# Routed network: the last product of a tile one tile later, behind the first product of another tile

## The edit

The last product of a tile runs in the even unit two units later than before, directly behind the first product (before, it stood behind the expert products of the even unit). The final addition, the transposes, the copy and the store are moved by a tile as well; their places within a unit stay. The slot of the result and the counts of the waits are shifted accordingly, and the drain has two more units.

```diff
--- before.py
+++ after.py
@@ -1717,21 +1717,22 @@
     R.final, R.turned, R.result = (sem("ffn_" + n) for n in ("final", "turned", "result"))
     b1, b2, b3, b_final, b_turned = m.bank[0:2], m.bank[2:4], m.bank[4:6], m.bank[6], m.bank[7]
     UNITS = HALF * TILES
+    LAST = 5
 
     def over_units(eng, unit):
 
 
-        for u in range(2 * RING):
+        for u in range(3 * RING):
             unit(u // 2, u % RING)
-        with eng.Fori(2, TILES // 2) as v:
+        with eng.Fori(3, TILES // 2) as v:
             for q in range(RING):
                 unit(v * 2 + q // 2, q)
-        for u in range(UNITS, UNITS + RING):
+        for u in range(UNITS, UNITS + LAST + 1):
             unit(u // 2, u % RING)
 
     def one_by_one(unit):
 
-        for u in range(UNITS + RING):
+        for u in range(UNITS + LAST + 1):
             unit(u // 2, u % RING)
 
     def runs(u, stage):
@@ -1751,6 +1752,13 @@
                         last = pe.matmul(b1[p][:, :], m.wt[half, W_FIN0 + p, :], m.y[half, bass.ds(t * NT, NT)],
                                          start=True, stop=True)
                     last.then_inc(R.mm1, 1)
+                if par == 0 and runs(u, 6):
+                    at_least(pe, R.relu3, u - 4)
+                    at_least(pe, R.final, t - 3)
+                    for p in range(HALF):
+                        last = pe.matmul(b_final[64 * p:64 * p + 64, :], m.wt[:, W_FOUT, 0:FEAT],
+                                         act3[:, (q + 2 + p) % RING], start=True, stop=True)
+                    last.then_inc(R.mm4, 1)
                 for st, src, dst, ready, free, done in (
                         (1, act1[:, 1 - par], b2, R.relu1, R.relu2, R.mm2),
                         (2, act2[:, par], b3, R.relu2, R.relu3, R.mm3)):
@@ -1764,16 +1772,9 @@
                             last = pe.matmul(dst[(q - st) % 2][:, c], expert[:, st - 1, (q - st) % RING, s, 0:HID],
                                              src[:, c], start=True, stop=True)
                         last.then_inc(done, 1)
-                if par == 0 and runs(u, 4):
-                    at_least(pe, R.relu3, u - 2)
+                if par == 1 and runs(u, 7):
                     at_least(pe, R.final, t - 2)
-                    for p in range(HALF):
-                        last = pe.matmul(b_final[64 * p:64 * p + 64, :], m.wt[:, W_FOUT, 0:FEAT],
-                                         act3[:, (q + p) % RING], start=True, stop=True)
-                    last.then_inc(R.mm4, 1)
-                if par == 1 and runs(u, 5):
-                    at_least(pe, R.final, t - 1)
-                    at_least(pe, R.result, t - 2)
+                    at_least(pe, R.result, t - 3)
                     for s in range(4):
                         last = pe.transpose(b_turned[:, 128 * s:128 * s + 128], final[:, s:NT:4],
                                             m.const[:, C_IDENT:C_IDENT + 128])
@@ -1813,20 +1814,20 @@
                         last = dve.tensor_scalar(act3[:, (q - 2) % RING, c], b3[par][:, c],
                                                  expert[:, 1, (q - 2) % RING, s, HID:HID + 1], 0.0, ALU.add, ALU.max)
                     last.then_inc(R.relu3, 1)
-                if par == 0 and runs(u, 4):
-                    at_least(dve, R.mm4, t - 1)
-                    at_least(dve, R.turned, t - 2)
+                if par == 0 and runs(u, 6):
+                    at_least(dve, R.mm4, t - 2)
+                    at_least(dve, R.turned, t - 3)
                     for s in range(2):
                         c = slice(SEG * s, SEG * s + SEG)
                         last = dve.scalar_tensor_tensor(
                             final[:, c].rearrange("p (i c) -> p c i", c=COLS),
                             b_final[:, c].rearrange("p (c i) -> p c i", i=SEG_ROWS), m.vec[:, V_BO:V_BO + 1],
-                            m.h[:, :, bass.ds((t - 2) * WIN + SEG_ROWS * s, SEG_ROWS)], ALU.add, ALU.add)
+                            m.h[:, :, bass.ds((t - 3) * WIN + SEG_ROWS * s, SEG_ROWS)], ALU.add, ALU.add)
                     last.then_inc(R.final, 1)
-                if par == 1 and runs(u, 5):
-                    slot = q // 2
-                    at_least(dve, R.turned, t - 1)
-                    at_least(dve, stored[slot], (t - 2 - slot) * 16)
+                if par == 1 and runs(u, 7):
+                    slot = 1 - q // 2
+                    at_least(dve, R.turned, t - 2)
+                    at_least(dve, stored[slot], (t - 3 - slot) * 16)
                     dve.tensor_copy(result[:, slot].rearrange("i p (s f) -> i p s f", f=FEAT),
                                     b_turned[:, :].rearrange("i (s p f) -> i p s f", p=HALF, f=FEAT)).then_inc(R.result, 1)
             over_units(dve, unit)
@@ -1851,12 +1852,12 @@
         @block.sync
         def _(sp):
             def unit(t, q):
-                if q % 2 == 1 and runs(t * 2 + 1, 5):
-                    slot = q // 2
-                    at_least(sp, R.result, t - 1)
+                if q % 2 == 1 and runs(t * 2 + 1, 7):
+                    slot = 1 - q // 2
+                    at_least(sp, R.result, t - 2)
                     stand_apart(sp, m.apart)
                     for p in range(HALF):
-                        sp.dma_start(out[bass.ds((t - 2) * NT + p * BROWS * COLS, NT), :]
+                        sp.dma_start(out[bass.ds((t - 3) * NT + p * BROWS * COLS, NT), :]
                                      .rearrange("(i s) f -> i (s f)", s=4), result[:, slot, p]).then_inc(stored[slot], 16)
             over_units(sp, unit)
             for slot in range(2):
```

## What the kernel has to compute

```
flat = x.reshape(-1, x.shape[-1])
h = relu(flat @ Wi.T + bi)                      # first product, 64 -> 128
for l in range(2):                              # two expert layers, 128 -> 128
    shared = h @ Ws[l].T + bs[l]
    routed = h @ Wr[l, e].T + br[l, e]          # e = the segment's expert
    h = relu(shared + routed + h)
out = h @ Wo.T + bo                             # last product, 128 -> 64
result = x_before_norm + out
```

## Baseline

| | |
|---|---|
| median of 3 runs | 766.24 us (765.67 to 767.07) |
| profiled execution, its own time | 766.84 us |
| span of the profiled execution | 765.0 us |
| routed network in the chain of waits | from about 653 us to the end |
| TensorE busy over the span | 709.1 us (93%) |
| TensorE busy, 664.34 to 696.27 us | 31.93 of 31.93 us, granted clock 1.00 |
| TensorE busy, 696.27 to 753.70 us | 57.43 of 57.43 us, granted clock 1.00 |
| TensorE busy, 753.70 to 765.00 us | 6.42 of 11.30 us, granted clock 0.95 |
| VectorE busy, 696.27 to 753.70 us | 31.43 us |

### Profiler output for the unedited kernel

How to read it: one execution, slowest core, us unless ns; L and a number is a source line. 1 busy time by engine, 2 the same in 40 slices (tenths; PEclk the granted TensorE clock), 3 DMA queues, 4 the chain that set the end, 5 groups by cost and what they waited for, 6 DMA issues and landing times. The chain is left out here.

```text
span 765.0 us, 22808 instructions
## 1 busy us (share of the span) xinstructions
PE 709.1 (93%) x8977; PEld 478.7 (63%) x8977; DVE 457.7 (60%) x744; ACT 448.5 (59%) x861; POOL 265.0 (35%) x284
## 2 busy tenths in 40 slices
PE   5589999999987989999999979997999798899997
PEld 3456666666654569777777869995555233466664
DVE  3589999999996561247768810002788545255555
ACT  2367777777766447433334546674888667444442
POOL 2988898998960162000000000000000077222220
PEclk9899999999999989999999989999999899799999
DMA  3022213331000351032343310000000000011111
GB/s 92 15 80 77 86 47 98 107 91 59 30 28 2 77 120 43 1 58 58 62 88 86 85 30 1 1 1 1 1 0 1 0 0 1 0 43 42 41 42 56
DMA packets 55066, 33.51 MB, mean 44 GB/s; under 512 B 25066, under 2 KB 51288, under 8 KB 55000
## 3 DMA queue, kind: packets, MB, share of 16 engines
q1 hardware_dynamic: 52086, 31.72, 15.8%
q10 hardware_dynamic: 2914, 0.84, 0.5%
HBM read 20.49 MB, written 4.72 MB: 33 GB/s over the span
## 5 line engine op out<-in xcount | busy, mean ns | idle before, releaser
L1571 ACT ACTIVATE big<-bank,dvec 128x128 f32 x256 | 93.9, 367 | 92.3 <-PE bank L1507 83.7
L1513 PE MATMUL bank<-big,wt 128*128 128x128 f32 x704 | 137.5, 278 | 1.7 <-DVE wt L411 1.7
L977 POOL CAST halves<-big 128x512 fp32r<-128x512 f32 x16 | 9.7, 609 | 323.2 <-ACT big L966 322.9
L1513 PEld LDWEIGHTS bank<-big,wt 128*128 128x128 f32 x704 | 108.2, 194 | 1.9 <-DVE wt L411 1.8
L1507 PE MATMUL bank<-big,wt 128*128 128x128 f32 x504 | 107.7, 296 | 0.0
L1507 PEld LDWEIGHTS bank<-big,wt 128*128 128x128 f32 x504 | 79.2, 192 | 31.7 <-issue 25.7
L775 ACT ACTIVATE big<-bank 128x1024 f32<-128x1024 f32 x64 | 65.5, 1024 | 40.7 <-PE bank L604 40.7
L704 DVE TENSOR_REDUCE big<-bank 128x16 f32<-128x1024 f32 x64 | 77.9, 1218 | 9.1 <-PE bank L591 8.8
L591 PE MATMUL bank<-big 32*64 32x256 f32 x1024 | 71.4, 394 | 11.4 <-POOL big L828 6.8
L707 DVE TENSOR_TENSOR big<-bank,big 128x1024 f32<-128x1024 f32 x64 | 78.4, 1224 | 3.9
L1764 PEld LDWEIGHTS bank<-big 128*128 128x128 f32 x256 | 47.0, 194 | 31.9 <-ACT big L1791 13.7
(11 more groups left out here) (170 smaller groups left out, 1325.0 us busy)
## 6 DMA issues: line engine op xcount, KB each, us to landing
big<-spread_mix SPq DMA_DIRECT2D x16, 512.0 KB, 6.0
big<-big SPq DMA_DIRECT2D x56, 128.0 KB, 2.0
big<-in_x SPq DMA_DIRECT2D x32, 128.0 KB, 2.4
big<-spread_in SPq DMA_DIRECT2D x16, 256.0 KB, 5.8
out<-big SPq DMA_DIRECT2D x32, 128.0 KB, 1.7
experts<-in_L_ffn_Wr SPq DMA_DIRECT2D x4, 512.0 KB, 4.4
const<-in_consts ACTq DMA_DIRECT2D x1, 450.0 KB, 4.1
spread_in<-wt ACTq DMA_DIRECT2D x8, 32.0 KB, 4.0
```

Source lines behind the costliest of these rows:

```text
L1513: pe.matmul(self.bank[g][par], self.w_b[g], x, start=True, stop=False)
L1571: act.activation(self.state_at(k, g), self.bank[g][par], self.m.ACT.Tanh, bias=self.bias).then_inc(ready[g], 1)
```

## A guess before measuring

The prediction took TensorE alone to set the end in the routed network, about 6.39 us per tile. It summed 766.2 + 5.2 (13 tiles) + 2.7 (drain) = 774.1 us and predicted 774.0 us, range 771.0 to 776.5.

## Timing with the edit

Slower: a run takes 1.0% more time than it did.

| | before | changed |
|---|---|---|
| median of 6 runs | 767.40 us (765.67 to 769.21) | 775.85 us (773.45 to 776.42) |
| profiled execution, its own time | 766.84 us | 774.28 us |
| span of the profiled execution | 765.0 us | 772.5 us |

The ratio of the changed kernel to the one before is 1.0105, 95% interval 1.0084 to 1.0126: slower by about 8 us. The two spans differ by 7.5 us. The three times behind the 766.24 us of the page before are among the six of this table, whose median is 767.40 us.

A forecast was written before the change was run, and what follows sets the result against it.

The forecast's parts named there:

- The addition ends about 2.15 us after the even group, the transposes wait 0.25 us: Steady tile: VectorE's activation then addition end 2.15 us after the even group; TensorE has 1.92 us of work, transposes wait 0.25.
- Transposes out of a wait take 0.75 us instead of 0.47: Steady tile, TensorE: transposes that start from a wait take 0.75 us instead of 0.47, as no weight load is hidden.
- One change between array shapes fewer returns some 0.1 us: Steady tile, TensorE: one array-shape change fewer may return some 0.1 us, guessed from the first and last products' 1.06 and 1.01.
- Net 0.4 us per tile, 5.2 us for 13 tiles: Steady part: 0.5 us lost per tile less 0.1 returned, net 0.4 us, so 5.2 us for 13 tiles.
- The drain costs 2.7 us net: Last tiles: 3.1 us and about 1.1 us more, less 1.5 us of work leaving the part before, net 2.7 us.
- the further round: Drain: a second tile's last product, addition and transposes one behind the other, 1.1 + 1.15 + 0.75 and hand-overs, 3.1 us.
- the rest: Drain: about 1.1 us because the product of tile 14 waits for the late transposes of tile 13.
- The way to the other side: Waits stay hidden, neighbouring products return 0.37 us per tile, 4.8 us, against 2.7 of drain: 764.1 us; chance of faster 0.05.

## Looking back

### Why the prediction was right

The change was forecast to make the kernel slower, from 766.2 to 774.0 us with 771.0 to 776.5 as the range. Measured were 775.85 us against 767.40 us, a ratio of 1.0105 (1.0084 to 1.0126). The direction and the mechanism were right; most terms of the sum were off in size, and that the sum fits as well as it does is in part luck, as said below. Of the 1.85 us between 774.0 and 775.85 us, 1.2 lie in the time before, 766.2 us then and 767.40 us with the later runs.

**The main cause.** In the even unit VectorE first does the third activation (0.88 us) and then the final addition (1.13 us), and TensorE's transposes wait for the addition. In the kernel before, the last product (1.01 us) and the odd unit's expert products (1.92 us) lay on TensorE between the activation's input and the transposes, 2.93 us; the addition ended 2.32 us after that input was ready and was covered. With the last product moved in front of the expert products only the odd unit's were left, and those took 1.71 us there (3.65 us for both units less 1.94 for the even one), while the addition ended 2.04 us after its activation's input was ready. The trace of the changed kernel shows a wait ahead of the transposes in each of 13 tiles, 0.38 to 0.40 us in ten of them, and the period per tile rose from 6.39 to 6.84 us. That this is the cause was shown by one edit: with TensorE's program of the changed kernel kept and only VectorE's addition put ahead of its activation, the period fell to 6.19 us and the time to 765.59 us, a ratio of 0.9976 (0.9956 to 0.9997).

**Step by step.**

- *The addition ends about 2.15 us after the even group, the transposes wait 0.25 us.* The addition ended 2.04 us after it (722.37 against 720.33 us): the hand-over from the activation, put at nothing, was 0.09 us the other way, as the addition started before the activation had ended (721.23 against 721.32). The wait was 0.38 us, longer than forecast, because the odd group took 1.71 us and not 1.92, see the third step.
- *Transposes out of a wait take 0.75 us instead of 0.47.* Measured: 0.75 us.
- *One change between array shapes fewer returns some 0.1 us.* Too small: it was 0.20 us, and the place was wrong. It did not show in the two neighbouring products, which kept their 1.06 and 1.01 us, but in the expert products, 3.65 us in one group instead of twice 1.92.
- *Net 0.4 us per tile, 5.2 us for 13 tiles.* Measured: 5.81 us over 13 periods, 0.45 us each. The term was a little too small: in a steady tile the exposed chain costs 0.66 us and gets 0.20 back, where 0.5 and 0.1 were put down.
- *The drain costs 2.7 us net.* The drain grew by 3.84 us where 4.2 were put down (the further round took 2.99 us and not 3.1, the rest 0.85 and not 1.1); 1.48 us of moved work left the fill, as forecast, and 0.19 us for a joined group left with it. Net 2.2 us. With the last product in the new place but for the same tile as before, the kernel took 772.88 us, a ratio of 1.0085 (1.0065 to 1.0105): most of the loss is there without the extra tile.
- *The way to the other side: no wait, and the neighbouring products return 0.37 us per tile.* As the change stood, there was a wait. With the addition ahead of the activation there was none; then 0.20 us per tile came back, about half of the 0.37, and the longer drain took part of that away again, which gave the 765.59 us above.

The sum of 7.9 us (5.2 for the 13 tiles and 2.7 for the drain) stands beside 7.20 us in the stage by the trace and about 8 us by the ratio. That the trace shows less than the two terms together, 5.81 + 2.2 = 8.0 us, is mostly the 0.72 us that one group of the fill took less at a granted clock of 1.00 instead of 0.83, which is no effect of the order of the work. The agreement of 7.9 with 8.0 is luck in so far as the errors cancel: the term for the 13 tiles was 0.6 us too small and the one for the drain 0.5 us too large, and within a tile a wait put 0.13 us too short stood against a return put 0.10 us too small.

A page of the Trainium skill bears on the 0.20 us: "TensorEngine Tiling (Array Packing)", section "Key Properties", states that a change of the tiling mode drains TensorE. The traces agree with it as far as they go: where the 64-row and the 64-column products are neighbours, a tile has three changes of array shape and not four, and the same products take 0.20 us less. They do not tell a drain from weight loads that can't be hidden at the head of a group, so which of the two it is stays open.

### What to carry to other kernels

A busy engine's instruction between a producer and a consumer on other engines is also cover. Before one is moved, add up what the other engine does one after the other in that stretch, in its own program order, and compare it with the work that stays: here 2.04 us on VectorE against 1.71 us left on TensorE, a wait of 0.38 us with the hand-over. The wait and the slower start of the transposes behind it cost 0.66 us per tile, 0.46 net of the 0.20 that one joined group gave back, in a stretch where TensorE had been busy without a gap. When work is moved on one engine, reorder its consumer on the other engine too: the same change with the addition first turned a loss of 1% into a gain of 0.2% (ratio 0.9976, 0.9956 to 0.9997), which is barely clear of no change at all.

### What the runs showed of the hardware that was not expected

- Sixteen expert instructions took 3.65 us in one group and 3.85 us in two groups of eight with a product of another array shape between, at a granted clock of 1.00 in both. The first product and the last product cost 1.06 and 1.01 us whether they were neighbours or not. In the drain of the kernel before, eight expert instructions directly behind the transposes, which have the same array shape, took 1.73 us in the chain. There the weight load started 0.12 us ahead of the first instruction (753.46 and 753.58 us in the timeline), while behind a product of another array shape the two start together (716.41 and 716.42 us). So about 0.2 us is spent at the head of a group of expert instructions that follows another array shape.
- Transposes whose input comes late cost more than the wait: 0.75 us against 0.47. In the timeline their first weight load and their first product start together at the end of the wait (722.41 and 722.42 us), and in the steady part before, the weight load started 0.21 us ahead (720.97 and 721.18 us).
- One and the same group of sixteen expert instructions in the fill took 4.37 or 4.38 us in three of the five traces and 3.65 us in two, with a mean granted clock of 0.83 or 0.84 against 1.00 in that stretch: part of it was at the lower level, 1.2 GHz, in the three. TensorE had been busy for about 5.5 of the 10 us ahead of 655 us, both before and after the change, at a granted clock of 0.81 and 0.74. What decides when the level rises is not shown here. This alone moves the stage in a profile by 0.7 us.
